# Linear attention solved with the keys as they are, their lengths moved into the decays' seeds and the rows of values

## The chip, the cores and the metric

The kernel runs on 8 cores of one Trainium2 chip. Each core works alone on 2 of the 16 sequences; the cores exchange nothing. A core has TensorE (PE, its weight loads shown as PEld), VectorE (DVE), ScalarE (ACT), GpSimd (POOL) and SyncE (SP, which starts the loads). The metric is the device time of the slowest core, in microseconds.

## What is computed

Four layers in a row, each added to its input and normalised: softmax attention, a gated feed-forward layer, linear attention with a delta rule, and a second gated feed-forward layer. The change touches the third alone. Of its reference, what matters:

```
q = _l2norm(q) * scale
k = _l2norm(k)                       # x * rsqrt(sum(x*x) + 1e-6)
g = -exp(A_log) * softplus(a + dt_bias);  beta = sigmoid(b)

def step(state, xs):
    q_t, k_t, v_t, g_t, beta_t = xs
    state = state * exp(g_t)
    kv_mem = einsum('bhvk,bhk->bhv', state, k_t)
    delta = (v_t - kv_mem) * beta_t
    state = state + einsum('bhk,bhv->bhvk', k_t, delta)
    return state, einsum('bhvk,bhk->bhv', state, q_t)
```

There are 16 heads of keys and queries, each with two heads of values, 256 positions and 128 features; q, k and v come from a projection, a causal convolution of 4 taps and silu.

## The kernel before

The recurrence is not stepped through. For each key head the kernel builds, in blocks of 128 by 128 positions, a matrix of key products times decays times -beta (`MP2`, delta_matrices in the trace), inverts the triangular part level by level, and solves for the rows of values with it. One core has 2 sequences (b = 0, 1) of 2 tiles each, so four blocks per key head.

`linear_attention` is a software pipeline over the key heads. It runs `front()`, then `step(n)` for n = 0 to 15, then `drain()`. In step n each engine works on several heads: `ahead` is head n + 1 (projection, convolution, norms, decays, matrices), `later` is n + 2 (its weights), `now` is n (the inversion in levels 0 to 6), `solving` is n - 1, `output` is n - 2. What falls outside 0 to 15 is left out: steps 0 and 1 have no `output`, step 0 has no `solving`, step 14 has no `later` and step 15 has neither `later` nor `ahead`. The order in each engine's queue is written out by hand in its own `step`. Engines wait for each other through semaphores that count up.

Names and lines, with the lines of the profile:

- ScalarE: `scale_out` (L1216) starts a convolution, `norm_of` (L1257) adds epsilon to the sums of squares of K or Q and stores them as qk_norm, `keep_v` (L1265, L1266) copies the turned rows of values out of PSUM as v_rounded and v_rows.
- GpSimd: `square` (L1098) squares K and Q, `rnorm` (L1106) raises 4 columns to -1/2, `seeds` (L1072, L1076) copies 8 columns of -beta and spreads them on a diagonal, `kqv_low` (L1083) and `wo_low` (L1110) split weights (w_kqv_low and w_out_low in the trace), `m16` (L1155) and `minus_i` (L1145) set diagonals, `scale_rows` is L1139, `y_low` L1114, `z_low` L1087.
- TensorE: `sums` (L1690) adds the squares, `rk_cast` (L1698) spreads the inverse lengths of K over a bank, `keys` (L1723, L1724) multiplies the keys with themselves and with Q, `first`, `residual`, `correction`, `carried` (L1833) solve, `turn_v` (L1708) turns the values, `level_left` and `level_right` invert.
- VectorE: `conv` (L1412), `scan` (L1424, L1425) runs the decays over the seeds, one call per pair of value head and sequence, each a scan of 256 columns and one of 128 (from head 1 on both its inputs lie in SBUF), `unit_k` (L1429) multiplies K by its spread inverse lengths, `residual` (L1546), `solved` (L1551, w_solved), `matrices` (L1439), `mask` (L1529), `gated` (L1518).

## Time and profile before

| what | value |
|---|---|
| time, median of 3 runs | 768.07 us (767.8 to 777.31) |
| the profiled execution, its own time | 768.51 us |
| its span, slowest core | 766.8 us (other cores from 762.5) |
| mean granted TensorE clock | 0.952 to 0.956 on all cores |
| busy, share of the span | PE 679.9 us (89%), DVE 583.5 (76%), ACT 437.5 (57%), POOL 370.4 (48%) |

The linear attention takes the span from about 117 to 660 us. The shares are means over four layers with different limits; inside the steps of the linear attention both PE and DVE are much fuller. In the list of waits of the page GpSimd comes first, with `POOL y_cols_low L1114 <- ACT y_cols_high L1240` (81.8 us in total) and `POOL m L1155 <- DVE delta_matrices L1439` (56.9 us); those are waits of an engine with time to spare.

### The profile page before, as it was taken

To read this page: it belongs to the slowest core of one execution; us is meant where nothing else is said; L and a number is where in the kernel's file an instruction comes from. 1 tells how busy PE (TensorE), PEld (TensorE's weight loads), DVE (VectorE), ACT (ScalarE), POOL (GpSimd) and SP (SyncE) were. 2 spreads that over 40 slices of the span, in tenths; PEclk is the share of its full clock that TensorE was granted. 3 is DMA by queue.
4 is the path that set the end of the run, shared out by engine and by line. 5 is a ranking of instruction groups with operands and counts; after the bars stand their busy time and mean duration, and the time that the engine had idled before them with its cause. 6 is when DMAs were issued, how large, how long until landed. Compare 5 with 4: busy or idle time off the path is not lost. (4 is left out here: it accounts for less than half of the span.)

```text
span 766.8 us, 16041 instructions; the slowest of 8 cores (762.5 to 766.8 us)
## 1 busy us (share of the span) xinstructions
PE 679.9 (89%) x6185; PEld 586.9 (77%) x6185; DVE 583.5 (76%) x1097; ACT 437.5 (57%) x987; POOL 370.4 (48%) x365
## 2 busy tenths in 40 slices
PE   5996868579899999999999999999999987849995
PEld 3663756458788888888888888888888877748885
DVE  1694355878898998989989899898998963556554
ACT  1352534256676676766767767677676656314541
POOL 2341524435357474564745647456474453326440
PEclk9998886789999999999999999999999999959998
DMA  8700001403305135052350513505132006700000
GB/s 244 244 3 2 1 0 32 70 7 64 69 17 84 18 68 82 4 84 16 70 85 1 85 15 70 83 3 83 13 74 56 16 15 101 92 0 1 2 1 28
DMA packets 22987, 38.36 MB, mean 50 GB/s; under 512 B 4800, under 2 KB 11008, under 8 KB 22144
## 3 DMA queue, kind: packets, MB, share of 16 engines
q1 hardware_dynamic: 22912, 37.34, 26.3%
q8 instruction: 50, 0.82, 0.4%
q14 instruction: 25, 0.20, 0.1%
HBM read 36.74 MB, written 0.59 MB: 49 GB/s over the span
## 5 line engine op out<-in xcount | busy, mean ns | idle before, releaser
L1412 DVE SCALAR_TENSOR_TENSOR conv_out<-delta_banks,taps_head,conv_out 128x510 f32<-128x510 f32 (+2 forms) x192 | 139.4, 739 | 6.7 <-ACT conv_out L1216 4.7
L1529 DVE TENSOR_TENSOR y<-delta_banks,c_level 128x512 f16<-128x512 f32 x112 | 77.2, 689 | 27.6 <-PE delta_banks L1796 25.5
L1114 POOL TENSOR_TENSOR y_cols_low<-XT,y_cols_high 128x1024 fp32r<-128x1024 f32 x14 | 33.2, 2369 | 81.8 <-ACT y_cols_high L1240 81.8
L1439 DVE TENSOR_TENSOR delta_matrices<-delta_banks,decay 128x768 f32<-128x768 f32 x64 | 58.2, 952 | 16.5 <-PE delta_banks L1724 15.2
L1682 PE MATMUL delta_banks<-XT_high,w_kqv_high 128*128 128x512 f32 x128 | 56.9, 445 | 6.0 <-PEq L520 3.6
L1216 ACT ACTIVATE conv_out<-delta_banks,taps_head 128x512 f32<-128x512 f32 x64 | 43.9, 686 | 29.3 <-PE delta_banks L1682 29.3
L1312 ACT ACTIVATE x<-delta_banks 128x512 f16<-128x512 f32 x80 | 47.6, 596 | 21.1 <-PE delta_banks L1814 21.0
L1317 ACT ACTIVATE t<-delta_banks 128x512 f16<-128x512 f32 x80 | 48.1, 602 | 11.5 <-PE delta_banks L1814 11.5
L1813 PEld LDWEIGHTS delta_banks<-y,t 128*128 128x128 f16 x640 | 42.4, 99 | 15.9 <-issue 8.3
L1424 DVE TENSOR_TENSOR_SCAN decay<-decays_spread,decay_seeds 128x256 f32<-128x256 f32 x60 | 54.5, 909 | 0.0
L1813 PE MATMUL delta_banks<-y,t 128*128 128x64 f16 x640 | 49.7, 194 | 4.4 <-DVE y L1529 4.0
L1682 PE MATMUL delta_banks<-XT_high,w_kqv_low 128*128 128x512 f32 x128 | 52.3, 409 | 0.0
L1682 PE MATMUL delta_banks<-XT_low,w_kqv_high 128*128 128x512 f32 x128 | 52.2, 408 | 0.0
L1253 ACT ACTIVATE conv_out<-conv_out 128x512 f32<-128x512 f32 x64 | 41.2, 644 | 16.0 <-DVE conv_out L1412 16.0
L1814 PE MATMUL delta_banks<-t,y 128*128 128x64 f16 x640 | 49.2, 194 | 0.0
L1098 POOL TENSOR_TENSOR qk_squares<-conv_out 128x512 f32<-128x512 f32 x32 | 33.3, 1041 | 30.4 <-ACT conv_out L1253 30.4
L1155 POOL TENSOR_SCALAR_AFFINE_SELECT m<-delta_matrices 128x512 f16<-128x512 f32 x32 | 19.6, 637 | 56.9 <-DVE delta_matrices L1439 56.9
L1741 PE MATMUL delta_banks<-w_out_high,y_cols_high 128*128 128x256 f32 x128 | 38.6, 302 | 8.5 <-DVE y_cols_low L1496 4.4
L1833 PE MATMUL delta_banks<-w_solved,delta_matrices 128*128 128x128 f32 x256 | 36.5, 285 | 10.6 <-DVE w_solved L1551 10.6
L1106 POOL TENSOR_TENSOR qk_rnorm<-qk_norm,c_mhalf 128x4 f32<-128x4 f32 x32 | 33.6, 1051 | 20.2 <-ACT qk_norm L1257 20.2
L1833 PEld LDWEIGHTS delta_banks<-w_solved,delta_matrices 128*128 128x128 f32 x256 | 31.1, 191 | 14.0 <-DVE w_solved L1551 13.9
L1814 PEld LDWEIGHTS delta_banks<-t,y 128*128 128x128 f16 x640 | 41.6, 98 | 0.2
(249 smaller groups left out, 2213.3 us busy)
## 6 DMA issues: line engine op xcount, KB each, us to landing
w_kqv_head<-in_w_in SPq DMA_DIRECT2D x16, 512.0 KB, 11.0
decays_spread<-decay_scratch SPq DMA_DIRECT2D x15, 512.0 KB, 9.8
w_z_head<-in_w_in SPq DMA_DIRECT2D x16, 256.0 KB, 5.5
w_out_head<-in_w_out SPq DMA_DIRECT2D x16, 256.0 KB, 10.1
up_words<-in_pg SPq DMA_DIRECT2D x1, 1024.0 KB, 11.0
up_words<-in_pu SPq DMA_DIRECT2D x1, 1024.0 KB, 13.7
up_words<-in_pd SPq DMA_DIRECT2D x1, 1024.0 KB, 14.8
delta_matrices<-in_sg SPq DMA_DIRECT2D x8, 128.0 KB, 5.4
```

Of the source, the lines that this page charges most:

```text
L1216: a.activation(cv[:, ct, :], bank[:, PB[ct], :], ACT.Copy, scale=cw[:, m % 2, ct, 3:4]).then_inc(s["conv_scaled"], 1)
L1253: a.activation(cv[:, ct, :], cv[:, ct, :], ACT.Silu).then_inc(s["silu_done"], 1)
L1312: a.activation(halves(flat(X16), lv, 0), packed(bank[:, XB[0], :], lv), ACT.Copy).then_inc(s["x_kept"], 1)
L1317: a.activation(halves(flat(T16), lv, 1), packed(bank[:, XB[1], :], lv), ACT.Copy).then_inc(s["t_kept"], 1)
L1412: v.scalar_tensor_tensor(acc[:, :, lag:256], raw[:, :, 0:256 - lag], cw[:, m % 2, ct, 3 - lag:4 - lag], acc[:, :, lag:256], ALU.mult, ALU. ...
L1424: v.tensor_tensor_scan(D[:, k, 0:256], by[:, k, :], seed[:, k, 0:256], 0.0, ALU.mult, ALU.add)
L1439: v.tensor_tensor(MP2[:, m % 3, 2 * b:2 * b + 2, part, :], bank[:, keys_bank(m, b, part), 0:384].unsqueeze(1).to_broadcast([P, 2, 384]), D ...
L1529: v.tensor_tensor(Y16[:, lv, :, :].rearrange("p g (b two s) -> p g b two s", two=2, s=1 << lv)[:, :, :, 0, :], bank[:, YB, :].rearrange("p ...
L1682: ins = t.matmul(bank[:, PB[ct], :], a[:, kk, ct * P:ct * P + P], b[:, kk, :], start=kk == 0 and k == 0, stop=kk == 1 and k == 2)
L1813: t.matmul(packed(bank[:, XB[0], o:o + 64], lv), T16[:, g, blocks[k]], halves(Y, lv, 0), start=True, stop=True)
L1814: last = t.matmul(packed(bank[:, XB[1], o:o + 64], lv), Y, halves(T16[:, g, blocks[k]], lv, 1), start=True, stop=True)
L1833: last = t.matmul(bank[:, to, blocks[k]], lhs(k), rhs[:, blocks[k]], start=True, stop=True)
```

## The change

The keys are no longer divided by their lengths. The products of the raw keys are |k|^2 too large in one factor each, so the inverse square length of a key, 1 / (sum + 1e-6), is multiplied into the seed of its decays (-beta / |k|^2), and the rows of values are multiplied by |k| when they are copied out of PSUM, which makes the solved rows those of the reference times |k|, as the raw keys want them. `rk_cast` and `unit_k` are gone, with `k_unit`. `seeds` takes the inverse square length (a power of -1 of 4 columns) and a product of 8 columns in place of the copy, and stands later in GpSimd's queue. `rnorm` is one instruction for Q instead of two for K and Q. `k_length` (a power of 1/2 of 4 columns) is new. `keep_v` has two activations with a scale column for each one it had, since each sequence's tile has a column of its own.

```diff
@@ seeds, rnorm and k_length on GpSimd
-                g.tensor_copy(nbs[:, :, :].rearrange("p t (b j) -> p t b j", b=2),
-                              nbeta[:, :, m * 2:m * 2 + 2].rearrange("p (b t) j -> p t b j", t=2)).then_inc(s["cols"], 1)
+                pool.wait_ge(s["norm_done"], m * 2 + 1)
+                g.tensor_tensor(k_inv[:, :], norm[:, 0:4], c["minus1"][:, :], ALU.pow).then_inc(s["k_inv"], 1)
+                pool.wait_ge(s["k_inv"], m + 1)
+                g.tensor_tensor(nbs[:, :, :].rearrange("p t (b j) -> p t b j", b=2), nbeta[:, :, m * 2:m * 2 + 2].rearrange("p (b t) j -> p t b j", t=2),
+                                k_inv[:, :].rearrange("p (b t) -> p t b", t=2).unsqueeze(3).to_broadcast([P, 2, 2, 2]), ALU.mult).then_inc(s["cols"], 1)
...
-            def rnorm(m, which):
-
-                pool.wait_ge(s["norm_done"], m * 2 + which + 1)
+            def rnorm(m):
+
+                pool.wait_ge(s["norm_done"], m * 2 + 2)
...
+                g.tensor_tensor(rr[:, :], norm[:, 4:8], c["mhalf"][:, 0:4], ALU.pow).then_inc(s["rnorm"], 1)
+
+            def k_length(m):
+
+                pool.wait_ge(s["norm_done"], m * 2 + 1)
+                if m:
+                    pool.wait_ge(s["v_kept"], m * 2)
+                g.tensor_tensor(k_len[:, :], norm[:, 0:4], c["half"][:, :], ALU.pow).then_inc(s["k_len"], 1)
@@ front() on GpSimd
-                seeds(0)
                 square(0, 0)
                 square(0, 1)
-                rnorm(0, 0)
+                seeds(0)
+                rnorm(0)
                 identities(g, 5, LEVELS).then_inc(s["filled"], 1)
-                rnorm(0, 1)
+                k_length(0)
@@ step(n) on GpSimd
-                ahead(seeds)
                 ahead(square, 0)
                 now(minus_i)
                 ahead(square, 1)
                 output(scale_rows)
-                ahead(rnorm, 0)
+                ahead(seeds)
                 later(kqv_low)
                 output(wo_low)
                 output(y_low)
+                ahead(k_length)
                 ahead(m16)
                 now(z_low)
-                ahead(rnorm, 1)
+                ahead(rnorm)
@@ keep_v on ScalarE
-                if half == 0:
-                    a.activation(VR2[:, m % 2, :], bank[:, 6, :], ACT.Copy)
-                a.activation(VT2[:, m % 2, half, :], bank[:, 6 + half, :], ACT.Copy).then_inc(s["v_kept"], 1)
+                act.wait_ge(s["k_len"], m + 1)
+                for out in (VR2[:, m % 2, :], VT2[:, m % 2, 0, :]) if half == 0 else (VT2[:, m % 2, 1, :],):
+                    for b in range(2):
+                        cols, tile = slice(b * 256, b * 256 + 256), 2 * b + half
+                        last = a.activation(out[:, cols], bank[:, 6 + half, cols], ACT.Copy, scale=k_len[:, tile:tile + 1])
+                last.then_inc(s["v_kept"], 1)
@@ VectorE and TensorE: unit_k and rk_cast are dropped, from front() and step(n) too, and keys() takes
-                for r, rhs in ((0, kn[:, :]), (1, cv[:, Q, :])):
+                k = cv[:, K, :]
+                for r, rhs in ((0, k[:, :]), (1, cv[:, Q, :])):
```

How the queues change at three places. First GpSimd in a full step, from the second square of head n + 1 to `m16`. Before:

```order
L1098 TENSOR_TENSOR qk_squares<-conv_out 128x512 [waits s_ss_done,s_silu_done]
L1139 TENSOR_TENSOR y_rows<-y_rows,o_gain 128x512 [waits s_y_raw,s_gain_done]
L1139 TENSOR_TENSOR y_rows<-y_rows,o_gain 128x512
L1106 TENSOR_TENSOR qk_rnorm<-qk_norm,c_mhalf 128x4 [waits s_q_fac,s_norm_done]
L1083 TENSOR_TENSOR w_kqv_low<-w_kqv_head,w_kqv_high 128x1024 [waits s_kqv_high]
L1110 TENSOR_TENSOR w_out_low<-w_out_head,w_out_high 128x512 [waits s_out_high]
L1114 TENSOR_TENSOR y_cols_low<-XT,y_cols_high 128x1024 [waits s_y_high]
L1155 AFFINE_SELECT m<-delta_matrices 128x512 [waits s_y_ready,s_mp_done]
```

And now:

```order
L1104 TENSOR_TENSOR qk_squares<-conv_out 128x512 [waits s_ss_done,s_silu_done]
L1151 TENSOR_TENSOR y_rows<-y_rows,o_gain 128x512 [waits s_y_raw,s_gain_done]
L1151 TENSOR_TENSOR y_rows<-y_rows,o_gain 128x512
L1075 TENSOR_TENSOR k_inverse_square<-qk_norm,c_minus 128x4 [waits s_norm_done,s_scanned]
L1077 TENSOR_TENSOR neg_beta_cols<-neg_beta_all,k_inverse_square 128x8 [waits s_k_inv]
L1081 AFFINE_SELECT decay_seeds<-neg_beta_cols 128x4x128 [waits s_cols]
L1081 AFFINE_SELECT decay_seeds<-neg_beta_cols 128x4x128
L1088 TENSOR_TENSOR w_kqv_low<-w_kqv_head,w_kqv_high 128x1024 [waits s_kqv_high]
L1122 TENSOR_TENSOR w_out_low<-w_out_head,w_out_high 128x512 [waits s_out_high]
L1126 TENSOR_TENSOR y_cols_low<-XT,y_cols_high 128x1024 [waits s_y_high]
L1118 TENSOR_TENSOR k_length<-qk_norm,c_half 128x4 [waits s_v_kept,s_norm_done]
L1167 AFFINE_SELECT m<-delta_matrices 128x512 [waits s_y_ready,s_mp_done]
```

The two powers of `rnorm` lay ahead of w_kqv_low and at the end of the step; now a power, a product and the two selections of the seeds stand in a row between y_rows and w_kqv_low, and the power of k_length stands between y_cols_low and m. Second VectorE in a full step, from mask 4 by the second call of `scan` to the gated rows (the scans are printed as SCALAR_TENSOR_TENSOR into decay). Before:

```order
L1529 TENSOR_TENSOR y<-delta_banks,c_level 128x32x16 [waits s_y_ready]
L1424 SCALAR_TENSOR_TENSOR decay<-decays_spread,decay_seeds 128x256
L1425 SCALAR_TENSOR_TENSOR decay<-decays_spread,decay_seeds 128x128
L1429 TENSOR_TENSOR k_unit<-delta_banks,conv_out 128x512 [waits s_rk_cast]
L1551 TENSOR_TENSOR w_solved<-delta_banks,w_first 128x512 [waits s_c2]
L1518 SCALAR_TENSOR_TENSOR XT<-delta_banks,c_norm_w,silu_z 128x512 [waits s_y_low,s_y_turned,s_zs_done] x2
```

And now:

```order
L1540 TENSOR_TENSOR y<-delta_banks,c_level 128x32x16 [waits s_y_ready]
L1439 SCALAR_TENSOR_TENSOR decay<-decays_spread,decay_seeds 128x256
L1440 SCALAR_TENSOR_TENSOR decay<-decays_spread,decay_seeds 128x128
L1562 TENSOR_TENSOR w_solved<-delta_banks,w_first 128x512 [waits s_c2]
L1529 SCALAR_TENSOR_TENSOR XT<-delta_banks,c_norm_w,silu_z 128x512 [waits s_y_low,s_y_turned,s_zs_done] x2
```

One instruction is gone there, k_unit, and w_solved follows the scan directly. Third ScalarE where one step ends and the next begins. Before:

```order
L1265 ACTIVATE v_rounded<-delta_banks 128x512
L1266 ACTIVATE v_rows<-delta_banks 128x512
L1304 ACTIVATE t_last<-delta_banks 128x512 x2
L1266 ACTIVATE v_rows<-delta_banks 128x512
L1216 ACTIVATE conv_out<-delta_banks,taps_head 128x512
```

And now:

```order
L1280 ACTIVATE v_rounded<-delta_banks,k_length 128x256 x2
L1280 ACTIVATE v_rows<-delta_banks,k_length 128x256 x2
L1319 ACTIVATE t_last<-delta_banks 128x512 x2
L1280 ACTIVATE v_rows<-delta_banks,k_length 128x256 x2
L1228 ACTIVATE conv_out<-delta_banks,taps_head 128x512
```

The three copies of 512 columns are six of 256, four of them ahead of t_last and two behind it, and all take a column of k_length.

## Rows read from the trace of the kernel before

**Rows 1.** timeline of VectorE, step 7 (start us, us, engine, line, out<-in, idle before)
```profile
368.27 0.69 DVE L1529 TENSOR_TENSOR y<-delta_banks,c_level 128x512 f16<-128x512 f32 x1
...
381.54 1.56 DVE L1424 TENSOR_TENSOR_SCAN decay<-decays_spread,decay_seeds 128x256 f32<-128x256 f32 x1
383.02 0.39 DVE L1425 TENSOR_TENSOR_SCAN decay<-decays_spread,decay_seeds 128x128 f32<-128x128 f32 x1
383.34 0.66 DVE L1546 TENSOR_TENSOR residual<-delta_banks,v_rows 128x512 fp32r<-128x512 f32 x1
...
385.47 0.66 DVE L1429 TENSOR_TENSOR k_unit<-delta_banks,conv_out 128x512 f32<-128x512 f32 x1
386.06 0.67 DVE L1551 TENSOR_TENSOR w_solved<-delta_banks,w_first 128x512 f32<-128x512 f32 x1
...
394.03 1.82 DVE L1439 TENSOR_TENSOR delta_matrices<-delta_banks,decay 128x768 f32<-128x768 f32 x2 [0.96 <-PE delta_banks L1724]
```

**Rows 2.** timeline of TensorE in the same step
```profile
368.07 0.64 PE L1833 MATMUL delta_banks<-v_rounded,t_last 128*128 128x128 f32 x4
...
383.73 0.60 PE L1698 MATMUL delta_banks<-c_ident,qk_rnorm 128*128 128x128 f32 x4
384.08 0.65 PE L1833 MATMUL delta_banks<-residual,t_last 128*128 128x128 f32 x4
...
386.78 1.16 PE L1833 MATMUL delta_banks<-w_solved,delta_matrices 128*128 128x128 f32 x8 [0.66 <-DVE w_solved L1551]
```

**Rows 3.** timeline of GpSimd in the same step
```profile
369.79 0.19 POOL L1072 COPY neg_beta_cols<-neg_beta_all 128x8 f32<-128x8 f32 x1
370.05 1.22 POOL L1076 TENSOR_SCALAR_AFFINE_SELECT decay_seeds<-neg_beta_cols 128x512 f32<-128x512 f32 x2
...
379.18 1.03 POOL L1106 TENSOR_TENSOR qk_rnorm<-qk_norm,c_mhalf 128x4 f32<-128x4 f32 x1 [1.19 <-ACT qk_norm L1257]
380.18 2.38 POOL L1083 TENSOR_TENSOR w_kqv_low<-w_kqv_head,w_kqv_high 128x1024 fp32r<-128x1024 f32 x1
383.41 1.28 POOL L1110 TENSOR_TENSOR w_out_low<-w_out_head,w_out_high 128x512 fp32r<-128x512 f32 x1 [0.85 <-ACT w_out_high L1234]
```

**Rows 4.** timeline of ScalarE, the seam between steps 6 and 7
```profile
365.22 0.60 ACT L1265 ACTIVATE v_rounded<-delta_banks 128x512 fp32r<-128x512 f32 x1 [3.07 <-PE delta_banks L1708]
...
366.19 1.10 ACT L1304 ACTIVATE t_last<-delta_banks 128x512 fp32r<-128x512 f32 x2
367.15 0.63 ACT L1266 ACTIVATE v_rows<-delta_banks 128x512 f32<-128x512 f32 x1
368.01 0.69 ACT L1216 ACTIVATE conv_out<-delta_banks,taps_head 128x512 f32<-128x512 f32 x1 [0.23 <-PE delta_banks L1682]
```

**Rows 5.** timeline of VectorE, first stage
```profile
42.27 0.87 DVE L772 TENSOR_SCALAR up_parts<-up_bytes 128x512 int32<-128x512 int32 x1
43.07 0.85 DVE L774 TENSOR_SCALAR up_parts<-up_bytes 128x512 int32<-128x512 int32 x1
...
46.70 0.43 DVE L780 TENSOR_SCALAR up_parts<-up_bytes 128x512 int32<-128x512 int32 x1
```

**Rows 6.** timeline of GpSimd, first stage, same microseconds
```profile
40.98 1.89 POOL L761 COPY up_bytes<-up_words 128x2048 uint8<-128x2048 uint8 x1
42.81 0.83 POOL L223 TENSOR_SCALAR_AFFINE_SELECT sa_exps<-sa_exps 128x512 f32<-128x512 f32 x1
```

**Rows 7.** timeline of VectorE, step 14, which has no w_kqv_low
```profile
606.19 0.68 DVE L1424 TENSOR_TENSOR_SCAN decay<-decays_spread,decay_seeds 128x256 f32<-128x256 f32 x1
...
608.28 1.61 DVE L1424 TENSOR_TENSOR_SCAN decay<-decays_spread,decay_seeds 128x256 f32<-128x256 f32 x1
```

**Rows 8.** timeline of GpSimd, lead-in ahead of step 0
```profile
132.62 1.01 POOL L1106 TENSOR_TENSOR qk_rnorm<-qk_norm,c_mhalf 128x4 f32<-128x4 f32 x1 [0.28 <-ACT qk_norm L1257]
```

**Rows 9.** timeline of VectorE, lead-in ahead of step 0
```profile
136.79 2.28 DVE L1412 SCALAR_TENSOR_TENSOR conv_out<-delta_banks,taps_head,conv_out 128x510 f32<-128x510 f32 x3
```

**Rows 10.** line L1257 on ScalarE: duration ns min/median/max, first and last start
```profile
L1257 ACT ACTIVATE qk_norm<-delta_banks,c_eps x32: 263/266/275, 132.3 to 603.6; 128x4 f32<-128x4 f32 x32
```

More of the change, by code:

```diff
@@ L494, in _ @@
             v.memset(c["mhalf"][:, :], -0.5)
+            v.memset(c["half"][:, :], 0.5)
+            v.memset(c["minus1"][:, :], -1.0)
             dve.wait_ge(s["constants"], 16 * len(constants))
@@ L921, in linear_attention @@
         norm = sb("qk_norm", [P, 8])
-        rr = sb("qk_rnorm", [P, 8])
-        kn = sb("k_unit", [P, 512])
+        rr = sb("q_rnorm", [P, 4])
+        k_len, k_inv = sb("k_length", [P, 4]), sb("k_inverse_square", [P, 4])
         aspread = sb("decays_spread", [P, 4, 256])
@@ L955, in linear_attention @@
         names = ("next_scaled next_high kqv_loaded taps_loaded0 taps_loaded1 z_loaded out_loaded out_high out_low y_high y_low kqv_high kqv_low z_high z_low cols proj conv_scaled conv_step conv_done silu_done "
-                 "pair spread scanned sq_done ss_done norm_done rnorm rk_cast k_unit filled v_turned v_kept kk_done mp_done m16_done "
+                 "pair spread scanned sq_done ss_done norm_done rnorm k_len k_inv filled v_turned v_kept kk_done mp_done m16_done "
                  "seeded minus_i z_done zs_done y_ready y_masked t_first xt_ready x_kept t_kept w0a w0a_kept r1 r1_kept c1 "
@@ L1098, in square @@
                 g.tensor_tensor(sq[:, which, :], cv[:, K + which, :], cv[:, K + which, :], ALU.mult).then_inc(s["sq_done"], 1)
-            def rnorm(m, which):
-                pool.wait_ge(s["norm_done"], m * 2 + which + 1)
+            def rnorm(m):
+                pool.wait_ge(s["norm_done"], m * 2 + 2)
                 if m:
                     pool.wait_ge(s["q_fac"], m)
-                o = 4 * which
-                g.tensor_tensor(rr[:, o:o + 4], norm[:, o:o + 4], c["mhalf"][:, 0:4], ALU.pow).then_inc(s["rnorm"], 1)
+                g.tensor_tensor(rr[:, :], norm[:, 4:8], c["mhalf"][:, 0:4], ALU.pow).then_inc(s["rnorm"], 1)
[4 more added lines that the diff above has]
+                g.tensor_tensor(k_len[:, :], norm[:, 0:4], c["half"][:, :], ALU.pow).then_inc(s["k_len"], 1)
             def wo_low(o):
@@ L1425, in scan @@
                 v.tensor_tensor_scan(D[:, k, 256:384], by[:, k, P:256], seed[:, k, 256:384], 0.0, ALU.mult, ALU.add).then_inc(s["scanned"], 1)
-            def unit_k(m):
-                dve.wait_ge(s["rk_cast"], m + 1)
-                v.tensor_tensor(kn[:, :], bank[:, PB[K], :], cv[:, K, :], ALU.mult).then_inc(s["k_unit"], 1)
             def matrices(m, b):
@@ L1467, in q_factor @@
             def q_factor(h):
[L1469 removed]
+                dve.wait_ge(s["rnorm"], h + 1)
                 if h >= 2:
                     dve.wait_ge(s["gain_done"], h - 1)
[L1472 removed]
+                q = rr[:, :].rearrange("p (b t) -> p t b", b=2)
                 for j in range(2):
@@ L1572, in front @@
                 scan(0, 1)
-                unit_k(0)
                 scan(0, 2)
@@ L1611, in step @@
                 ahead(scan, 1)
-                ahead(unit_k)
                 solving(solved, 1)
@@ L1691, in sums @@
                 last.then_inc(s["ss_done"], 1)
-            def rk_cast(m):
-                pe.wait_ge(s["rnorm"], m * 2 + 1)
-                pe.wait_ge(s["norm_done"], m * 2 + 1)
-                for tt in range(4):
-                    last = t.transpose(bank[:, PB[K], tt * P:tt * P + P], rr[:, tt:tt + 1].to_broadcast([P, P]), c["ident"][:, :])
-                last.then_inc(s["rk_cast"], 1)
             def turn_v(m, half):
@@ L1712, in keys @@
                 if b == 0:
-                    pe.wait_ge(s["k_unit"], m + 1)
                     pe.wait_ge(s["norm_done"], m * 2 + 2)
@@ L1720, in keys @@
                 o = b * 256
-                for r, rhs in ((0, kn[:, :]), (1, cv[:, Q, :])):
+                k = cv[:, K, :]
+                for r, rhs in ((0, k[:, :]), (1, cv[:, Q, :])):
                     to = keys_bank(m, b, r)
-                    t.matmul(bank[:, to, 0:256], kn[:, o:o + P], rhs[:, o:o + 256], start=True, stop=True)
-                    last = t.matmul(bank[:, to, 256:384], kn[:, o + P:o + 256], rhs[:, o + P:o + 256], start=True, stop=True)
+                    t.matmul(bank[:, to, 0:256], k[:, o:o + P], rhs[:, o:o + 256], start=True, stop=True)
+                    last = t.matmul(bank[:, to, 256:384], k[:, o + P:o + 256], rhs[:, o + P:o + 256], start=True, stop=True)
                 last.then_inc(s["kk_done"], 1)
@@ L1826, in front @@
                     sums(0, b)
-                rk_cast(0)
                 for b in range(2):
@@ L1912, in step @@
                 solving(gate, 1)
-                ahead(rk_cast)
                 solving(correction, 1)
@@ L1969, in program @@
              (("ident", [P, P]), ("level", [P, 7, 256]), ("causal", [P, 384]),
-              ("parity", [P, 2]), ("norm_w", [P, 1]), ("one", [P, 1]), ("eps6", [P, 1]), ("mhalf", [P, 8]))}
+              ("parity", [P, 2]), ("norm_w", [P, 1]), ("one", [P, 1]), ("eps6", [P, 1]), ("mhalf", [P, 8]), ("half", [P, 4]), ("minus1", [P, 4]))}
         c["ident16"] = sb("ident16", [P, P], F16)
```

3 lines of the change are left out of this document (1 added, 2 removed).

## The prediction

> **What bounds the kernel now.** I read the table of cores first (762.5 to 766.8 us, so one core speaks for all), then the waits, then the timelines of one step of the linear attention, since 14 of its 16 steps are alike: the same scan begins at 381.54 in step 7 and at 606.19 in step 14 [rows 1, 7], so a step takes (606.19 - 381.54) / 7 = 32.09 us, and 0.1 us per step is 1.6 us in all. The reader is to see in [rows 1] that VectorE has no idle time noted from 368.27 to its matrices, then 0.96 us in which it waits for TensorE's product of keys. TensorE is nearly as full, but where it waits, it is for VectorE: 0.66 us for w_solved [rows 2]. So the loop closes as follows: VectorE from mask 1 through the convolutions, scans, residual, w_solved and matrices; then TensorE from keys through out_product, turn_v and level_left; then mask 1 again. What VectorE loses or gains between 368.27 and the matrices is a loss or gain of the step. GpSimd has idle time everywhere, yet it matters through one thing, which the first scan shows: it takes 1.56 us, and a scan of the same shape takes 0.68 when GpSimd is not at work [rows 1, 7]. It ends 0.54 us after w_kqv_low, which runs from 380.18 to 382.56 [rows 3]: the scan, which reads both inputs from SBUF, stood still until that GpSimd instruction was over. The residual behind it reads a PSUM bank and takes its usual 0.66. In step 14, which has no w_kqv_low, the second scan meets w_out_low instead and takes 1.61 [rows 7].
>
> **The change, part by part.**
>
> *Removed.* unit_k: VectorE's multiplication at 385.47 pushes w_solved to 386.06, so 0.59 us a step, on the path [rows 1]: w_solved lets TensorE go on 0.72 us after it starts [rows 2]. rk_cast: TensorE's four transposes start at 383.73 and the next product at 384.08, 0.35 us. But that product waits for the residual, which ends at 383.34 + 0.66 = 384.00 [rows 1, 2]. I cost rk_cast at nothing, since VectorE's lateness covers it; if it did not, 0.35 us more would come back.
>
> *keep_v on ScalarE.* Three copies of 512 columns become six of 256 with a column of k_length as scale. Such a copy is not in the trace. With a column operand, 512 columns take 0.69 us [rows 4] and 4 columns 0.266 [rows 10], so 0.83 ns a column, and 256 take 0.475. Neighbours overlap by about 0.10 (365.22 to 366.19 holds two of 0.60), so 0.37 each. The first four take 1.48 instead of 0.97, the last two 0.74 instead of about 0.50. The last v_kept, now at 367.15 + 0.63 = 367.78 [rows 4], moves by 0.51 + 0.21 = 0.72 to 368.50. TensorE's `first`, now at 368.07 [rows 2], moves to 368.57, and everything in its queue with it. ScalarE's scaling for K moves from 368.01 to 368.40 and ends at 369.09; the convolution of K, which follows mask 1 at 368.27 + 0.61 = 368.88, moves by 0.27, and that of Q, whose projection stands behind `first`, by about 0.40. No slack follows, since both engines are full until the residual. I take 0.40 a step, with bounds of 0.27 and 0.50. The Trainium skill (ScalarE: Activation LUTs, What ACT_TABLE_LOAD costs) gives 186 ns plus 0.833 ns a column, 93 ns for a column operand and 93 ns of overlap between neighbours. By an estimate from these figures 256 columns cost 0.40 instead of 0.37, and the total would be some 2 us higher; for 512 columns it gives 0.705 where the trace shows 0.69.
>
> *seeds, moved and made longer.* They were at 369.79, long before their use. They now stand behind the norm of K, where rnorm(0) stood (379.18). The order: a power of 4 columns, as long as the 1.03 us of rnorm [rows 3]; a hop of 0.07 (369.79 + 0.19 to 370.05); a product of 8 columns; a hop; the two selections, 1.22. The product is not in the trace: the copy of the same 8 columns takes 0.19, a power of 4 columns 1.03. It is plain arithmetic, nearest to the copy: 0.19. seeds end at 379.18 + 1.03 + 0.07 + 0.19 + 0.07 + 1.22 = 381.76, 0.2 us behind the 381.54 at which VectorE wants to scan. This wait by itself is small.
>
> *What stands behind seeds on GpSimd* is w_kqv_low, ready long before (it began the instant rnorm let it, at 380.18). GpSimd begins its next instruction some 0.03 us before the last one's end, at 381.73, and VectorE has to be woken first. So w_kqv_low runs from 381.73 to 384.11 and covers all of the scan, where it had covered 1.0 us. The scan ends 0.54 later, at 384.65. Next is w_out_low, ready since 383.41, that is, waiting while the scan runs. Who is let in after the scan? [Rows 5, 6] have this pattern once. VectorE's shift at 42.27 stands behind a GpSimd copy (0.87 us, 0.43 alone); GpSimd's next select, begun at 42.81, takes 0.83 instead of 0.61 (half of a pair's 1.22 [rows 3]) because it waits for that shift; and VectorE's following shift, with no gap ahead of it, takes 0.85 again. So they took turns. By turns w_out_low goes in between the scan's two halves. Its end, by the same rows (select's end = shift's end + 0.61 - 0.11), is 384.65 + 1.28 - 0.11 = 385.82; the second half ends at 385.82 + 0.39 - 0.15 = 386.06, and the residual begins at 385.99 instead of 383.34: 2.65 us later. The Trainium skill (SBUF — State Buffer, Who interferes with whom) has the rule that the one that issues first holds the shared ports for its whole instruction; by it w_out_low, issued ahead of the scan's second half, goes first too, and the total is that of the turns. No row shows it for a scan.
>
> *Behind the residual* nothing else meets GpSimd: w_out_low is over, and y_cols_low waits for gated as before. TensorE's correction, level_right and y_turn move with the residual. So a full step costs 2.65 - 0.59 + 0.40 = 2.46 us. Full steps, with both w_kqv_low and w_out_low, are 2 to 13: 12 x 2.46 = 29.5. Step 1 has no w_out_low (residual 1.55 later, at 384.89): 1.55 - 0.59 + 0.40 = 1.36. Step 0 has no `first` either: 0.96. Step 14 has no w_kqv_low: about 0.2 - 0.59 + 0.40 = 0. Step 15 has keep_v alone: 0.2.
>
> *The other GpSimd moves.* k_length is a third power of some 1.03 us a head, between y_cols_low and m16; m16, the next in GpSimd's queue, waits for VectorE's matrices now, so the power is hidden, and without that cover it would cost its 1.03. rnorm goes last, where the second rnorm stood. SP's loads wait for w_kqv_low and for scans as before, with most of a step of slack.
>
> *The lead-in.* seeds(0) were done before the scans; they now follow the norm at 132.62 [rows 8] and end at 132.62 + 2.58 = 135.20. Four pairs of scans of 0.60 + 0.32 follow, to 138.88, and the convolution of V0 that began at 136.79 [rows 9] moves by 2.1 us, and all of step 0 after it.
>
> *Sum.* 29.5 + 1.4 + 1.0 + 0.2 + 2.1 = 34 us on the profiled run's own 768.5 us (span 766.8), which stands 0.4 above the median of 768.07: 802.5 us.
>
> **The rivals.**
> *No turns (789.5 us).* VectorE keeps the ports for both halves of the scan, or slips in ahead of w_kqv_low and then waits for it between its halves. Either way only the 2.4 us of w_kqv_low count: the residual is 1.55 to 1.64 late, a step costs 1.36, and 12 x 1.36 + 4.7 = 21. For it: the halves follow each other with no gap on VectorE. Against it: [rows 5, 6].
> *The scans get through (about 778 us, not slower by 2%).* If VectorE is awake before w_kqv_low takes hold, and keeps the ports, both halves run at 381.83 and the residual comes 0.6 earlier than now. The second scan then meets w_kqv_low, which has been pushed to 382.75 to 385.1, and loses 1.2: -0.6 + 1.2 - 0.59 + 0.40 = 0.4 a step, with the other steps and the lead-in 9.5 in all. If it met nothing at all, the step would gain 0.8 and the total would be about 762. The point that decides is 0.1 us at 381.76; GpSimd's queue needs no wake-up there, which speaks against it.
> *A dear product (about 815 us).* If the 8-column product costs 1.03 like a power, seeds end 0.84 later and so does all behind: 13 x 0.84 = 11 and a little.
>
> **How the numbers follow.** Turns 0.48; no turns 0.25; scans get through, with its gain case, 0.15; dear product or another loss 0.12. The prediction is the turns' 802.5; its own range, from the bounds of keep_v and some tenths in seeds, is 796 to 809. To leave out no more than 2 in 10 the range goes from 774 (most of the third case) to 814. A change under 2% (753 to 783) can hardly be told from none here. Slower by over 2%: all of the first two cases, the fourth, and little of the third, 0.79; within 2% 0.16; faster 0.05, for a gain that no row shows.
>
> **What would show it.** In the profile after: the first scan at about 2.8 us and its second half at about 1.5 instead of 0.39 (turns), or 0.39 (no turns); w_out_low longer than 1.28; the 8-column product at 0.2; `first` 0.5 us later behind mask 1's start; no k_unit, and w_solved directly behind the second scan; the lead-in's matrices 2 us later; a step of 34.5 us. A first scan under 1 us, or a step near 32, would show the main step of the argument wrong.

## The result and the profile after

The changed kernel takes 800.46 us (median of 4, 797.45 to 801.4), 1.041 times the kernel before (95% interval 1.036 to 1.046): slower. The profiled execution took 801.4 us. The predicted time was 802.5 us. In some executions the cores of one die run several per cent longer at a lower granted clock, whatever the kernel; all ratios here leave these out (two of the seven executions of rows_first below).

| what | before | after |
|---|---|---|
| profiled execution, its own time | 768.51 us | 801.4 us |
| span, slowest core | 766.8 us | 799.7 us (core 1; the others from 794.6) |
| mean granted TensorE clock | 0.951 to 0.956 | 0.941 to 0.951 |
| busy DVE / PE / POOL | 583.5 / 679.9 / 370.4 us | 602.3 / 682.6 / 390.8 us |
| a full step (interval between two selections `m` on GpSimd) | 32.09 us | 34.15 us |

The table of groups of VectorE says where it went. The line is the scan of 256 columns (L1424, now L1439) and of 128 columns (L1425, now L1440), 60 calls each in steps 0 to 14. Before:

```profile
L1424 DVE TENSOR_TENSOR_SCAN decay<-decays_spread,decay_seeds 128x256 f32<-128x256 f32 x60 | 54.5, 909 | 0.0
L1425 DVE TENSOR_TENSOR_SCAN decay<-decays_spread,decay_seeds 128x128 f32<-128x128 f32 x60 | 23.5, 392 | 0.0
```

After:

```profile
L1439 DVE TENSOR_TENSOR_SCAN decay<-decays_spread,decay_seeds 128x256 f32<-128x256 f32 x60 | 70.8, 1179 | 4.9 <-POOL decay_seeds L1081 4.9
L1440 DVE TENSOR_TENSOR_SCAN decay<-decays_spread,decay_seeds 128x128 f32<-128x128 f32 x60 | 35.9, 598 | 0.0
```

The scans do the same work and take 28.7 us more, while the wait for the seeds, the thing that the move made visible, is only 4.9 us. This is one step, VectorE's timeline, the place of [rows 1]:

```profile
384.38 0.69 DVE L1540 TENSOR_TENSOR y<-delta_banks,c_level 128x512 f16<-128x512 f32 x1
385.23 2.97 DVE L1427 SCALAR_TENSOR_TENSOR conv_out<-delta_banks,taps_head,conv_out 128x510 f32<-128x510 f32 x4 [0.16 <-ACT conv_out L1228]
...
398.06 2.81 DVE L1439 TENSOR_TENSOR_SCAN decay<-decays_spread,decay_seeds 128x256 f32<-128x256 f32 x1 [0.31 <-POOL decay_seeds L1081]
400.79 1.42 DVE L1440 TENSOR_TENSOR_SCAN decay<-decays_spread,decay_seeds 128x128 f32<-128x128 f32 x1
402.12 0.66 DVE L1557 TENSOR_TENSOR residual<-delta_banks,v_rows 128x512 fp32r<-128x512 f32 x1
...
404.22 0.66 DVE L1562 TENSOR_TENSOR w_solved<-delta_banks,w_first 128x512 f32<-128x512 f32 x1
...
412.18 0.96 DVE L1450 TENSOR_TENSOR delta_matrices<-delta_banks,decay 128x768 f32<-128x768 f32 x1 [0.97 <-PE delta_banks L1725]
```

GpSimd in the same microseconds, and its power of the next step, 34.15 us on; compare [rows 3]:

```profile
395.36 1.02 POOL L1075 TENSOR_TENSOR k_inverse_square<-qk_norm,c_minus 128x4 f32<-128x4 f32 x1 [1.25 <-ACT qk_norm L1269]
396.46 0.20 POOL L1077 TENSOR_TENSOR neg_beta_cols<-neg_beta_all,k_inverse_square 128x8 f32<-128x8 f32 x1
396.74 1.22 POOL L1081 TENSOR_SCALAR_AFFINE_SELECT decay_seeds<-neg_beta_cols 128x512 f32<-128x512 f32 x2
397.92 2.40 POOL L1088 TENSOR_TENSOR w_kqv_low<-w_kqv_head,w_kqv_high 128x1024 fp32r<-128x1024 f32 x1
400.26 1.66 POOL L1122 TENSOR_TENSOR w_out_low<-w_out_head,w_out_high 128x512 fp32r<-128x512 f32 x1
...
411.12 1.00 POOL L1118 TENSOR_TENSOR k_length<-qk_norm,c_half 128x4 f32<-128x4 f32 x1
...
429.51 1.02 POOL L1075 TENSOR_TENSOR k_inverse_square<-qk_norm,c_minus 128x4 f32<-128x4 f32 x1 [1.25 <-ACT qk_norm L1269]
```

w_kqv_low begins 0.14 us ahead of the first scan, and the scan ends at 400.87, 0.55 us after w_kqv_low (400.32). Then w_out_low, 1.28 us long alone [rows 3], takes 1.66, and the scan's second half, 0.39 alone [rows 1], takes 1.42. TensorE stands still for it:

```profile
402.84 0.66 PE L1833 MATMUL delta_banks<-residual,t_last 128*128 128x128 f32 x4 [2.83 <-DVE residual L1557]
```

Before, TensorE waited for a residual once in the whole execution, 0.8 us. After, by the view of the waits (total, times, longest):

```profile
PE delta_banks L1833 <- DVE residual L1557: 36.5, 14, 2.8
```

### The profile page after: what moved, and what is told of

Read it like the earlier page. It is cut to its first block and busy times, and to the rows that moved or that the text cites. A ratio compares the mean times of both kernels' runs of the same rounds, so it can differ in the third digit from the quotient of the medians.

```text
span 799.7 us, 15967 instructions; the slowest of 8 cores (794.6 to 799.7 us)
## 1 busy us (share of the span) xinstructions
PE 682.6 (85%) x6121; PEld 585.1 (73%) x6121; DVE 602.3 (75%) x1083; ACT 446.8 (56%) x1035; POOL 390.8 (49%) x381
## 5 line engine op out<-in xcount | busy, mean ns | idle before, releaser
L1439 DVE TENSOR_TENSOR_SCAN decay<-decays_spread,decay_seeds 128x256 f32<-128x256 f32 x60 | 70.8, 1179 | 4.9 <-POOL decay_seeds L1081 4.9
L1833 PE MATMUL delta_banks<-residual,t_last 128*128 128x128 f32 x128 | 19.8, 278 | 36.5 <-DVE residual L1557 36.5
L1833 PEld LDWEIGHTS delta_banks<-residual,t_last 128*128 128x128 f32 x128 | 17.8, 194 | 44.6 <-DVE residual L1557 42.4
L1724 PE MATMUL delta_banks<-conv_out 128*128 128x256 f32 x128 | 43.3, 422 | 1.4 <-ACT qk_norm L1269 0.4
```

The lines of the kernel that those rows point to most:

```text
L1439: v.tensor_tensor_scan(D[:, k, 0:256], by[:, k, :], seed[:, k, 0:256], 0.0, ALU.mult, ALU.add)
L1724: t.matmul(bank[:, to, 0:256], k[:, o:o + P], rhs[:, o:o + 256], start=True, stop=True)
```

## The experiments

**The move of the seeds alone.** The kernel before, with the seeds behind the power for K; nothing else of the change.

```diff
 def step(n):
     output(gain_pow)
-    ahead(seeds)
     ahead(square, 0)
...
     ahead(rnorm, 0)
+    ahead(seeds)
     later(kqv_low)
```

> The kernel before, with the seeds moved behind the first rnorm on GpSimd and nothing else: same copy, same selections, rk_cast, unit_k and three copies in keep_v stay. The seeds then end at the same place as in the changed kernel (behind a power of 1.02 us), with w_kqv_low and w_out_low behind them. Turns theory: in a full step the first half of the first scan takes about 2.8 us, its second half about 1.4 instead of 0.39, w_out_low 1.65; the step goes from 32.09 to 32.09 + 2.65 = 34.7 us, since unit_k is still there, and the total to about 768 + 12 x 2.65 + 4 = 804 us. Rival, that the changed kernel's loss comes from keep_v's six copies or from the longer chain of norms: the step stays near 32.1 to 32.6 and the total under 778.

Measured: 805.81 us (one run). An undisturbed full step takes 34.5 us, five or six on each core take 34.7 to 35.2; the scans are those of the changed kernel, on VectorE and on GpSimd:

```profile
399.29 2.80 DVE L1424 TENSOR_TENSOR_SCAN decay<-decays_spread,decay_seeds 128x256 f32<-128x256 f32 x1
402.00 1.42 DVE L1425 TENSOR_TENSOR_SCAN decay<-decays_spread,decay_seeds 128x128 f32<-128x128 f32 x1
```

```profile
399.15 2.38 POOL L1083 TENSOR_TENSOR w_kqv_low<-w_kqv_head,w_kqv_high 128x1024 fp32r<-128x1024 f32 x1
401.50 1.64 POOL L1110 TENSOR_TENSOR w_out_low<-w_out_head,w_out_high 128x512 fp32r<-128x512 f32 x1
```

The undisturbed step is 0.2 us under the 34.7 expected. The seeds come a little earlier here than in the changed kernel, since the copy of -beta does not wait for the power (it begins 0.97 us after the power did, the product there 1.10), and the residual is 2.47 us late where it is 2.67 there. Why five or six steps are longer is taken up under wo_away.

So the whole loss comes with the place of the seeds. The raw keys themselves give some of it back (805.81 against 800.46).

**The copies of the rows alone.** The kernel before, with the three copies of `keep_v` as six of 256 columns, scaled by a column of ones.

```diff
-                if half == 0:
-                    a.activation(VR2[:, m % 2, :], bank[:, 6, :], ACT.Copy)
-                a.activation(VT2[:, m % 2, half, :], bank[:, 6 + half, :], ACT.Copy).then_inc(s["v_kept"], 1)
+                for out in (VR2[:, m % 2, :], VT2[:, m % 2, 0, :]) if half == 0 else (VT2[:, m % 2, 1, :],):
+                    for b in range(2):
+                        cols = slice(b * 256, b * 256 + 256)
+                        last = a.activation(out[:, cols], bank[:, 6 + half, cols], ACT.Copy, scale=c["one"][:, 0:1])
+                last.then_inc(s["v_kept"], 1)
```

> The kernel before, with keep_v as six copies of 256 columns scaled by a column of ones and nothing else. The prediction had 0.40 us a step for this (32.5 a step, 774 us in all). What the trace of the changed kernel suggests instead: the convolution of K starts 0.25 us later behind mask 1, but the small o_gain product then finds GpSimd's square nearly over (0.30 us instead of 0.55) and takes the 0.25 back, so the step stays at 32.1 and the total within 1 us of 768.

Measured: 768.09 us, steps of 32.09 us as before. The copies take what was worked out (two calls of 256 in 0.84 us, ScalarE's timeline):

```profile
397.12 0.84 ACT L1267 ACTIVATE v_rounded<-delta_banks,c_one 128x256 fp32r<-128x256 f32 x2 [3.03 <-PE delta_banks L1710]
```

and VectorE's convolution of K starts 0.85 us behind mask 1 as in the changed kernel (384.38 to 385.23), 0.24 later than before. But behind it stands an instruction of 8 columns, o_gain. Before, it took 0.55 us:

```profile
373.00 0.55 DVE L1465 TENSOR_TENSOR o_gain<-o_gain_pow,q_factor 128x8 f32<-128x8 f32 x1
```

and with the late convolutions 0.30:

```profile
373.07 0.30 DVE L1467 TENSOR_TENSOR o_gain<-o_gain_pow,q_factor 128x8 f32<-128x8 f32 x1
```

Before, GpSimd's square of K runs from 372.49 to 373.53, and o_gain, which reads both inputs from SBUF, ends 0.02 us after it. Arriving later it waits less, and the delay is gone again: the copies cost nothing in a step.

**w_kqv_low out of the way.** The changed kernel, with w_kqv_low behind y_cols_low instead of behind the seeds.

```diff
     ahead(seeds)
-    later(kqv_low)
     output(wo_low)
     output(y_low)
+    later(kqv_low)
     ahead(k_length)
```

> The changed kernel with w_kqv_low behind y_cols_low in GpSimd's queue; w_out_low stays directly behind the seeds, but has to wait for ScalarE until about 1.5 us after them. Turns theory: the first scan takes 0.68 and 0.39, the second meets the end of w_out_low for about 0.5 us; the step falls from 34.15 to about 31.5, the total to about 764. Rival, that the place of the seeds by itself costs (norm chain, idle TensorE): the step stays over 33.

Measured: 770.36 us, step 31.55 us. VectorE's first two calls of the scan:

```profile
383.43 0.69 DVE L1439 TENSOR_TENSOR_SCAN decay<-decays_spread,decay_seeds 128x256 f32<-128x256 f32 x1 [0.30 <-POOL decay_seeds L1081]
384.04 0.40 DVE L1440 TENSOR_TENSOR_SCAN decay<-decays_spread,decay_seeds 128x128 f32<-128x128 f32 x1
385.54 1.21 DVE L1439 TENSOR_TENSOR_SCAN decay<-decays_spread,decay_seeds 128x256 f32<-128x256 f32 x1
```

The wait for the seeds is still there, 0.30 us; the 2.81 are gone; w_out_low, which runs from 384.92 to 386.20 here, meets the second call instead. 2.6 us a step hang on what stands behind the seeds, not on the seeds. The total is 6 us above the 764 expected: steps 0 to 2 together are still 4.6 us longer than before, and the lead-in 2.2 us.

**The turn alone.** The changed kernel, with w_out_low held back until the first two calls of the scan are done.

```diff
+    ahead(behind_scans)        # waits for s["scanned"] >= 4 * m + 2
     output(wo_low)
```

> The changed kernel with w_out_low held until the second call of scan is done; w_kqv_low stays directly behind the seeds. Turns theory: the first half of the first scan still takes 2.8, its second half 0.39 instead of 1.42; the step falls by 1.0 to 1.1, to about 33.1, and the total to about 788. If the second half is slow for a reason of its own (not w_out_low between the halves), it stays near 1.4 and the step at 34.1.

Measured: 799.07 us. The turn went as expected:

```profile
396.98 2.81 DVE L1444 TENSOR_TENSOR_SCAN decay<-decays_spread,decay_seeds 128x256 f32<-128x256 f32 x1 [0.31 <-POOL decay_seeds L1081]
399.70 0.39 DVE L1445 TENSOR_TENSOR_SCAN decay<-decays_spread,decay_seeds 128x128 f32<-128x128 f32 x1
```

so w_out_low does go in between the halves in the changed kernel, and its share is 34.15 - 33.13 = 1.02 us in the steps that show it. But none or two of the twelve full steps on a core take 33.13; nine to eleven take about 34.0, and the total missed by 11 us. The cause is in the stretches behind TensorE's wait (columns: PE, PEld, DVE, ACT, POOL busy with calls, then the granted clock, the DMA share and GB/s):

```profile
400.73 0.66 PE L1838 MATMUL delta_banks<-residual,t_last 128*128 128x128 f32 x4 [1.81 <-DVE residual L1562]
```

```profile
398.00:400.00 2.00, 0.93 (x4) 0.40 (x3) 2.00 (x2) 1.41 (x3) 1.23 (x1) 1.00 0.00 0
400.00:402.00 2.00, 1.27 (x19) 1.26 (x20) 2.00 (x5) 0.08 (x1) 0.00 (x0) 1.00 0.00 0
402.00:404.00 2.00, 2.00 (x21) 1.81 (x17) 2.00 (x4) 1.08 (x2) 1.28 (x1) 0.60 0.00 0
404.00:406.00 2.00, 2.00 (x16) 1.82 (x15) 1.64 (x5) 1.06 (x6) 0.00 (x0) 0.54 0.00 0
```

After a wait of 1.81 us the clock is granted at half (1.2 GHz) for most of the 4 us in the last two rows (0.60 and 0.54 on average), and the step gets 0.9 us longer. In one of the two steps of 33.1 us on the same core the wait is as long (1.80 us) and the clock stays at 1.00. In the changed kernel the wait is 2.83 us, yet in the step shown above the clock stays at 1.00 throughout; there it fell in one step of core 1 and in three of cores 3 and 5 (steps of 35.0 to 35.2):

```profile
607.50:610.00 2.50, 2.21 (x29) 1.98 (x29) 2.50 (x6) 0.58 (x2) 0.00 (x0) 0.90 0.00 0
610.00:613.00 3.00, 3.00 (x19) 2.85 (x19) 2.63 (x5) 1.51 (x8) 0.00 (x0) 0.51 0.02 5
```

Why a shorter wait brings the fall nearly every time and a longer one seldom, these runs do not settle.

**Both out of the way.** The changed kernel with this order on GpSimd:

```diff
     ahead(seeds)
-    later(kqv_low)
+    ahead(behind_scans)
     output(wo_low)
+    ahead(k_length)
     output(y_low)
-    ahead(k_length)
+    later(kqv_low)
     ahead(m16)
```

> The changed kernel with both weight splits taken from behind the seeds: w_out_low and k_length held until the second call of scan is done, w_kqv_low behind y_cols_low, then m16. If GpSimd's two splits were the whole loss, the first scan takes 0.68 and 0.39, the second too, k_length costs the third some 0.2, and a full step is 34.15 - 2.46 - 0.6 or about 31.2 us; the total about 758 us, below the kernel before. If the lead-in and steps 0 and 1 keep their 7 us more, it is nearer to 762. Rival, that TensorE's queue is the next limit: the step stays at 31.5 as in the run with w_kqv_low alone moved.

Measured: 759.57 us (median of 4), 0.989 of before (0.984 to 0.993), a gain of under 2%, with steps of 31.01 us and all scans at 0.68 to 0.69 and 0.40.

**The same order in the kernel before.** To tell the reordering from the keys:

```diff
     ahead(rnorm, 0)
-    later(kqv_low)
+    ahead(behind_scans)
     output(wo_low)
     output(y_low)
+    later(kqv_low)
     ahead(m16)
```

> The kernel before, keys divided by their lengths as before, with w_out_low held until the second call of scan is done and w_kqv_low behind y_cols_low. It asks whether the gain of such an order needs the change at all. The scan's 0.85 us behind w_kqv_low goes away and nothing else changes: a step of 32.09 - 0.85 = 31.25, the total about 756 us, with the lead-in and step 0 as before. Rival: TensorE's queue or w_solved hides it, the step stays above 31.7 and the total above 762.

Measured: 758.25 us (median of 4), 0.987 of before (0.984 to 0.991), steps of 31.17 us, lead-in 2.2 us shorter than in both_away. Repeated as before_away2, its expectation stands with residual_first below: 757.76 us (median of 6), ratio 0.988 (0.986 to 0.991). The gain over before is the reordering's. The raw keys are worth 0.16 us a step against a kernel with the same order, and the lead-in takes that back. In both_away TensorE is busy for all but 0.14 us of a step (columns as above; the first is the length):

```profile
345.00:376.00 31.00, 30.86 (x317) 27.40 (x317) 27.65 (x48) 22.89 (x56) 19.69 (x19) 1.00 0.23 53
```

That looks like the reason why unit_k's 0.59 us are not worth more, but it is not: early_away below has the same matmuls in a step of 30.62 us, with TensorE busy for 30.51 of it. TensorE is as full in the shorter step. What eats the 0.59 us is the place of the seeds, as that run shows.

**Seeds early, splits left in place.** The changed kernel with `seeds` where the kernel before had it, as a copy; this leaves the inverse square lengths out of the computation.

```diff
     output(gain_pow)
+    ahead(seeds)
     ahead(square, 0)
...
-    ahead(seeds)
     later(kqv_low)
```

> The changed kernel with the seeds a copy of -beta again and at their old place at the start of the step, in the lead-in too; the inverse square lengths are left out of the computation. unit_k and rk_cast stay away, keep_v and k_length stay. With no norm ahead of the seeds, w_kqv_low follows y_rows directly and is over before the first scan. Turns theory: no scan is slow, a step is 32.09 - 0.59 - 0.85 = 30.65 us and the total about 746. If the removal of unit_k brings nothing by itself (TensorE as the limit), the step is 31.2 or more.

Measured: 794.94 us, undisturbed steps of 33.58 us (five of the eleven from step 3 to 13 take 34.8 to 35.0): a miss by 49 us, and the most instructive run. No scan waits for seeds now, and the first is free (0.68 and 0.40). But w_kqv_low, with no power and no seeds ahead of it, starts 5.6 us ahead of the first scan, where it was 1.4 us ahead before [rows 1, 3], and meets something else. GpSimd, then VectorE:

```profile
385.98 2.35 POOL L1085 TENSOR_TENSOR w_kqv_low<-w_kqv_head,w_kqv_high 128x1024 fp32r<-128x1024 f32 x1
```

```profile
386.15 2.20 DVE L1485 TENSOR_TENSOR q_factor<-q_factor 128x8 f32<-128x8 f32 x1
388.27 1.39 DVE L1424 SCALAR_TENSOR_TENSOR conv_out<-delta_banks,taps_head,conv_out 128x506 f32<-128x506 f32 x2
...
393.70 1.59 DVE L1436 TENSOR_TENSOR_SCAN decay<-decays_spread,decay_seeds 128x256 f32<-128x256 f32 x1
```

An instruction of 8 columns, 0.17 us alone, took 2.20 us, until w_kqv_low was over, and what follows it on VectorE came 2.0 us later; w_out_low then cost the second call of the scan 0.9 us. What matters is which two-SBUF-input instruction of VectorE w_kqv_low meets, however small it is.

**Seeds early, splits out of the way.** The same with the order of both_away; it too leaves the inverse square lengths out.

> As both_away, but with the seeds copied early as in the kernel before; the inverse square lengths are left out of the computation. The run early_seeds had w_kqv_low and w_out_low left in VectorE's way, and its steps were 33.58 us although no scan waited for seeds. Theory: the place of the splits alone decides, and the seeds' late place costs nothing by itself. Then with the splits away a step takes 30.9 to 31.0 us as in both_away (31.01), q_factor's 8-column product is back at about 0.2 us, the lead-in is as in early_seeds (18.8 or 20.7 us, 5.5 us shorter than in both_away) and the total is 754 us (752 to 756). Rival: the late seeds do cost something in both_away, by a few tenths of a us in the first scan; then a step is 30.5 to 30.7 and the total 748 to 750.

Measured: 743.8 us, steps of 30.62 us: a miss in favour of the rival, whose total (748 to 750) is still 4 us too high. q_factor is back at 0.17 and the first scan follows mask 3 (y) by 398.75 - 396.72 = 2.03 us:

```profile
395.33 0.17 DVE L1490 TENSOR_TENSOR q_factor<-q_factor 128x8 f32<-128x8 f32 x1
...
396.72 0.68 DVE L1542 TENSOR_TENSOR y<-delta_banks,c_level 128x512 f16<-128x512 f32 x1
...
398.75 0.68 DVE L1441 TENSOR_TENSOR_SCAN decay<-decays_spread,decay_seeds 128x256 f32<-128x256 f32 x1
```

In both_away it is 374.28 - 371.86 = 2.42 us:

```profile
371.86 0.68 DVE L1545 TENSOR_TENSOR y<-delta_banks,c_level 128x512 f16<-128x512 f32 x1
...
374.28 0.69 DVE L1444 TENSOR_TENSOR_SCAN decay<-decays_spread,decay_seeds 128x256 f32<-128x256 f32 x1 [0.30 <-POOL decay_seeds L1081]
```

So the late seeds cost 0.39 us a step (31.01 against 30.62), all of it in front of the first scan, where the wait of 0.30 is the visible part, plus about 5.5 us in the lead-in. With the collisions gone the place of the seeds does have a price of its own. It is also what eats the gain of the raw keys: against before_away (31.17) the step without unit_k is 0.55 us shorter, nearly the 0.59 that unit_k took, and 0.16 is left when the seeds are late.

**Rows first in the lead-in.** both_away, with VectorE's convolutions of V0 and V1 of head 0 put ahead of the scans that wait for the seeds.

```diff
 def front():
...
+    for lag in (1, 2, 3):
+        conv(0, V0, lag)
+    for lag in (1, 2, 3):
+        conv(0, V1, lag)
     scan(0, 0)
...
     scan(0, 3)
-    for lag in (1, 2, 3):
-        conv(0, V0, lag)
     matrices(0, 0)
     matrices(0, 1)
-    for lag in (1, 2, 3):
-        conv(0, V1, lag)
```

> The changed kernel with both weight splits moved out of the scans' way (as in both_away), and in the lead-in VectorE convolves V0 and V1 of head 0 ahead of the four pairs of scans. In the trace of both_away VectorE waits 5.15 us for seeds(0) there, while ScalarE has scaled the first row of values by about 126 us and the second at 127.68 + 0.68 = 128.36; the two convolutions take 2.2 and 2.3 us. If what the raw keys cost in the lead-in is only VectorE's empty wait, the matrices come 2.1 to 2.3 us and mask 0 of step 0 some 4.0 to 4.4 us earlier, steps stay at 31.0 us, and the total is 755.5 us (754 to 757), 0.983 to 0.985 of the kernel before. Rival: TensorE then waits for the splits of head 1's weights or its masks in step 0 instead, and the total stays at 759.

Measured: 753.52 us (median of 7), 0.980 of before (0.976 to 0.985), 0.5 us under the range expected: the fastest kernel here that leaves nothing out, though whether it gains 2% is not clear. In the changed kernel VectorE had this in its lead-in:

```profile
133.72 0.69 DVE L1439 TENSOR_TENSOR_SCAN decay<-delta_banks,decay_seeds 128x256 f32<-128x256 f32 x1 [5.91 <-POOL decay_seeds L1081]
```

and now

```profile
128.35 4.72 DVE L1432 SCALAR_TENSOR_TENSOR conv_out<-delta_banks,taps_head,conv_out 128x510 f32<-128x510 f32 x6 [0.51 <-ACT conv_out L1233]
133.00 0.69 DVE L1444 TENSOR_TENSOR_SCAN decay<-delta_banks,decay_seeds 128x256 f32<-128x256 f32 x1
```

The lead-in, from TensorE's first product with w_kqv_high to the first m, is 2.0 us shorter (22.2 or 24.5, by core, against 24.2 or 26.5), step 0 another 0.45, and the steps are the same 31.0; the rest of the difference of 6 us between the medians, 3.6 us, is in no step of the linear attention, and this order did not bring it. It goes with the granted clock of both_away's slower cores (0.940 to 0.946, here 0.953 to 0.958 on all): behind 604 us both_away's core 0 has 152.5 us left at a clock of 0.85, and core 1 here 147.0 at 0.92. Why the clock differs there is open. The expected 4.0 to 4.4 us for mask 0 came to 2.9, since mask 0 now waits 1.21 us for TensorE, which waits for `m`; by mask 1 it is 2.0.

**The residual ahead of the scan.** rows_first, with VectorE's second residual put ahead of the first scan, to fill the 0.30 us.

```diff
-    ahead(scan, 0)
     solving(residual, 1)
+    ahead(scan, 0)
     now(mask, 4)
```

> As rows_first, and in VectorE's step the residual of the second tile stands ahead of the first scan. In both_away (same steps as rows_first) VectorE waits 0.30 us for seeds in front of that scan (374.28), while TensorE's product for the residual was over at about 371.2; early_away, where the seeds were never waited for, had steps of 30.62. If the late seeds cost only that wait, the residual fills it: step 30.7 us (30.6 to 30.8), total 749.5 us (748 to 751.5), ratio to the kernel before 0.975 to 0.979. Rival: TensorE, busy 30.86 of 31.00 us, is the bound now, the step stays at 30.9 to 31.0, and the total at 753.

> The kernel before with the two splits moved, once more, now on the same chip as residual_first. Its steps were 31.17 us and its lead-in 21.87, the total 758.25 us. It should repeat at 757 to 760 us. What the change of the keys is worth once its own costs are out of the way is then the difference to residual_first: 8 to 9 us if the expectations above hold (0.45 us in each of 13 steps, and step 0 and 1), against about 4.5 us by the rival.

Measured: 757.11 us, 0.986 of before (0.984 to 0.987), steps of 31.30 us, worse than rows_first:

```profile
376.48 0.69 DVE L1562 TENSOR_TENSOR residual<-delta_banks,v_rows 128x512 fp32r<-128x512 f32 x1 [0.58 <-PE delta_banks L1838]
```

I had taken the wrong one of two products of the same line for the residual's input; the right one comes 0.58 us after VectorE could take it. A wait of 0.30 was swapped for one of 0.58, and the step grew by 0.29, so what VectorE loses here the step still loses. Against before_away2 on the same chip the difference is under 1 us: neither of the two figures expected.

## Where the prediction was right and where it was wrong

By its own steps, first for a full step:

- *The scan stands still for all of w_kqv_low, then takes turns with w_out_low.* Right, and shown: 2.81 and 1.42 us, the residual at 402.12 - 384.38 = 17.74 us behind mask 1 against 383.34 - 368.27 = 15.07 [rows 1], 2.67 later where 2.65 was forecast. seeds_late has it without the rest of the change, kqv_away takes the first part away, wo_away the second. The Trainium skill (SBUF — State Buffer, Who interferes with whom) gives the shared ports to the one that issues first for its whole instruction. For the order the trace agrees: w_kqv_low, 0.14 us ahead of the scan, kept it waiting for all of its length, and w_out_low went ahead of the second half. w_out_low's 1.66 for 1.28 is a wait too: it began at 400.26, while the first half was still at work, and the rule would have the first half, which issued ahead of it, finish first, as it did.
- *unit_k's 0.59.* Right: w_solved comes 2.10 us behind the residual, before 2.72 [rows 1], 0.62 less.
- *The product at 0.19, the power at 1.03, seeds 0.2 late.* Right in the durations, 0.20 and 1.02. The wait is 0.31 us, and the scan is set back by 0.39, not by 0.2 (398.06 is 2.42 us behind mask 3, as in both_away). Had the product cost like a power, the third rival would have stood; it is out.
- *keep_v, 0.40.* Wrong. This is the term that failed: it is 0.00, by six_copies. The copies are as slow as worked out (medians of 0.47 and 0.49), and the convolution is 0.24 us late, but "no slack follows" was false: o_gain had 0.25 us of waiting in it ([rows 1] do not show it, and I had read past its 0.55). The other half of the argument was a wait that does not exist. The prediction let TensorE's `first` wait for the last of these copies and start 0.5 us later behind mask 1. But they are the copies of head n + 1, and `first` in the next step works on head n, whose rows were copied a step before. It starts 0.20 us ahead of mask 1 (384.18 and 384.38), as before (368.07 and 368.27 [rows 1, 2]), and 0.44 us before the last copies end at 384.62:

```profile
383.74 0.88 ACT L1280 ACTIVATE v_rows<-delta_banks,k_length 128x256 f32<-128x256 f32 x2
```

```profile
384.18 0.64 PE L1833 MATMUL delta_banks<-v_rounded,t_last 128*128 128x128 f32 x4
```

  So the step is +2.06 us, not +2.46.
- *Step 14 at 0.* Wrong, for most of it by the same term: 31.55 against 32.10, -0.55. The 0.40 for keep_v falls away. The seeds set the first scan back by 0.40 here, not 0.2, and the second scan then meets less of w_out_low (1.20 us instead of 1.61 [rows 7]), which the prediction did not have: 0.40 - 0.41 - 0.59 = -0.60.
- *Steps 0 and 1, 0.96 and 1.36.* Too small. On core 1 step 0 went from 32.94 to 37.15 and step 1 from 29.61 to 30.65, together +5.3. On five of the eight cores the loss lies otherwise, about +1.4 in step 0, +2.7 in step 1 and +3.2 in step 2, but the three steps together are 7.1 to 7.4 longer on every core, against 4.8 forecast. In step 0 of core 1 TensorE waits 3.69 us for one mask, where before it waited 1.59, and the clock is at half for longer:

```profile
167.95 0.23 PE L1814 MATMUL delta_banks<-y,t 128*128 128x64 f16 x1 [3.69 <-DVE y L1540]
```

```profile
168.00:172.00 4.00, 2.82 (x28) 2.49 (x29) 2.90 (x6) 1.08 (x2) 0.00 (x0) 0.50 0.00 0
172.00:176.00 4.00, 3.31 (x30) 2.85 (x30) 2.56 (x5) 1.60 (x3) 0.00 (x0) 0.50 0.36 30
176.00:180.00 4.00, 4.00 (x24) 3.64 (x22) 1.97 (x3) 0.74 (x3) 0.49 (x1) 0.57 0.94 61
```

  The prediction moved the residual's price to these steps and left the clock out, although TensorE is emptier there.
- *The lead-in, 2.1.* Right: 2.2 us, by VectorE's 5.91 us of waiting for seeds(0).
- *The clock.* Not in the sum at all. The full steps in which it falls cost 0.9 to 1.0 more each; on core 1 it is one (35.12).

The sum for core 1, from its own spans (763.2 and 799.7, +36.5): stages ahead of the linear attention +2.1, lead-in +2.2, steps 0 and 1 +5.3, step 2 +2.0, steps 3 to 12 10 x 2.06 = +20.6, step 13 +3.0, step 14 -0.5, behind it +1.9. The 2.1 and the 1.9 lie outside the stage that was changed, and the second goes with a granted clock of 0.88 there. That the 802.5 us came so close is partly luck: too much for keep_v (4.8 us over twelve steps) stood against 3 us too little for steps 0 and 1, and about 1 us too little for the clock. The forecast of slower and the collision as its cause held; the total is closer than its terms. The chances do not add up either: the three cases named for slower by over 2% have 0.48 + 0.25 + 0.12 = 0.85, not 0.79.

Of the rivals, "no turns" is out (the second half takes 1.42, not 0.39), and "the scans get through" is out (2.81, not under 1). The point that decides it was called right: w_kqv_low is 0.14 us ahead of VectorE, which had to be woken.

## What to carry to other kernels

Before an instruction is moved on GpSimd, ask what stands behind it, when that will start, and which of VectorE's instructions with two SBUF inputs it will then meet. A wait of 0.3 us was the visible price here and 2.3 us more of standing still the real one. The cheapest repair was to move the long splits away from the scans (about 1.2% faster than before, with or without the change). Filling the wait in the lead-in brought 2.5 us more; the rest of the 2.0% of that kernel was not traced to it. And from the gain of a removed instruction (unit_k, 0.59 us) goes what its replacement makes the same engine wait: 0.55 us were left of it with early seeds, 0.16 with late ones. That TensorE was busy for 30.86 of 31.00 us did not show that it set the step.
